# Distance attention: a step's logarithm and exponential in two spans of eight units instead of three spans of four, four and eight

## The chip, the cores and the metric

The kernel runs on one core of a Trainium2 chip. The metric is the device time of one execution in microseconds (us); several executions are timed and their median is given. PE is TensorE (matrix products), ACT is ScalarE (activations), DVE is VectorE, POOL is GpSimd, SP issues most of the DMAs.

## The reference

The program is a two-layer transformer on one sequence of 2048 tokens and 128 channels. The first attention layer takes more than half of the time and is the only part that the change touches. Its weights come from distances between queries and keys, not from their dot products:

```python
def _cdist(Q, K):
    q2 = jnp.sum(Q * Q, axis=-1)
    k2 = jnp.sum(K * K, axis=-1)
    qk = jnp.einsum('hbtd,hbsd->hbts', Q, K)
    d2 = q2[..., :, None] + k2[..., None, :] - 2.0 * qk
    return jnp.sqrt(jnp.maximum(d2, 0.0))
...
W = jnp.power(EPS + _cdist(Q, K), -P_POW)            # EPS 1e-4, P_POW 2, 16 heads of 64
W = W / (EPS + jnp.sum(W, axis=-1, keepdims=True))
A = jnp.einsum('hbts,hbse->hbte', W, V)
H = G * A
```

A feed-forward layer with weights rounded to four bits, a causal attention with rotary positions and a feed-forward layer in frequency space follow.

## The kernel before

**Steps and units.** Distance attention walks 32 steps: eight pairs of heads, and for each pair four blocks of 512 queries. A step has 16 units, one for each 128 keys. A unit is a tile of 128 keys by 1024 numbers (512 queries for each of the two heads). Units are numbered through, 512 in all, and unit u lives in slot u mod 24 of a ring in SBUF called weights.

**What a unit goes through.** PE computes its scores (four products, lines 543 and 544). DVE scales and clips them into the ring (`clip`, line 757). ACT takes the square root in place (line 604), then the logarithm of root plus EPS (line 611), then the exponential of minus twice that (line 613), which gives the weight. POOL adds the 16 weight tiles of a step to a running sum (lines 651 and 655), and PE multiplies the weights with the values (`mix`, line 559).

**Batches on ACT.** Square root and logarithm/exponential need different tables on ACT, each change of table being an ACT_TABLE_LOAD (lines 598 and 605). So ACT takes a whole step as one batch: load, roots of 8, 4 and 4 units (ROOTS), load, and then spans (SPANS) in each of which a logarithm is followed by its exponential. The first step is cut into batches of 4, 4 and 8 units (BATCHES), and the last step's spans have a list of their own, LAST_SPANS.

**Order around it.** All engines run a fixed program and meet by counting semaphores. In a slot for unit c of step s, PE computes the scores of that unit, then mixes the unit 23 places back (LAG), then runs a side piece of that slot, if there is one. One of the pieces is D (`total`, line 487), in slot 4: PE sums POOL's totals of step s-2 over the keys, so it waits until POOL has added all 16 units of that step. DVE does the clips in the same order, with the evictions of the pieces between them; `clip(g)` overwrites the ring slot of unit g-24 and waits until that unit has been both mixed and added. The roots of a step wait for the clips of its first 8, 12 and 16 units.

**Who sees a span end.** The exponential of a span raises the semaphore weighed by the number of its units. POOL and PE wait for it in pieces of four units (PIECE, `weights_there`).

```python
def weights_there(u):
    if u >= TOTAL - PIECE:
        return u + 2 if u % 2 == 0 else None
    return u + PIECE if u % PIECE == 0 else None
```

Of the kernel before, what the change touches and what calls it, by code (L numbers as in the profile page):

```python
# [100 lines left out]
def distance_attention(nc, ctx, x, xnT, constants, x_in, pairs_in, pairs_out, table_in, k_store, fp4_in, fp4_out, next_moments):  # L101
# [21 lines left out]
    ROOTS = {4: (4,), 8: (4, 4), 16: (8, 4, 4)}  # L123
    BATCHES = (4, 4, 8) + (16,) * (STEPS - 1)
    PIECE = 4
    SPANS = {4: (4,), 8: (4, 4), 16: (4, 4, 8)}
    LAST_SPANS = (4, 4, 4, 2, 2)

    head_w = sb("head_w", [P, 2, PW])
# [456 lines left out]
    def _(act):  # L586
# [9 lines left out]
        for batch in BATCHES:  # L596
# [8 lines left out]
            act.preload_act_table_set(LOG_EXP_SET)  # L605
            for span in LAST_SPANS if first + batch == TOTAL else SPANS[batch]:
                w = weights[:, first % RING:first % RING + span, :]
# [1427 lines left out]
def run(nc, x_in, pairs_in, pairs_out, pair_table_in, identity_in, rows_in, gate_in, up_in, down_in,  # L2035
        causal_in, causal_out, rotary_in, masks_in, minus_in, dft_in, freq_in, out):
    with ExitStack() as ctx:
        x = ctx.enter_context(nc.sbuf_tensor("x", [P, TILES, E], F32))
        xnT = ctx.enter_context(nc.sbuf_tensor("xnT", [P, T], F32))
        k_store = nc.dram_tensor("k_store", (2, P, 2, 2, T), F32).ap()  # L2040
        fp4_in = [gate_in.rearrange("p c e -> p (c e)"), up_in.rearrange("p c e -> p (c e)"), down_in]
        fp4_store = [nc.dram_tensor(f"fp4_store{n}", t.shape, F32).ap() for n, t in enumerate(fp4_in)]
        minus_identity = ctx.enter_context(nc.sbuf_tensor("minus_identity", [P, P], F32))
        identity = ctx.enter_context(nc.sbuf_tensor("identity", [P, P], F32))
        bias_rows = ctx.enter_context(nc.sbuf_tensor("bias_rows", [P, 3, E], F32))
        moments = ctx.enter_context(nc.sbuf_tensor("moments", [P, TILES, 2], F32))
        constants = [(identity[:, :], identity_in), (bias_rows[:, :, :], rows_in), (minus_identity[:, :], minus_in)]
        with ExitStack() as stage:
            distance_attention(nc, stage, x, xnT, constants, x_in, pairs_in, pairs_out, pair_table_in, k_store, fp4_in,
                               fp4_store, moments)  # L2050
        with ExitStack() as stage:
            fp4_feed_forward(nc, stage, x, fp4_store, identity, moments)
        with ExitStack() as stage:
            layer_norm(nc, stage, x, xnT, identity, "ln2")
        with ExitStack() as stage:
            causal_attention(nc, stage, x, xnT, causal_in, causal_out, rotary_in, masks_in, minus_identity, identity,
                             bias_rows[:, 1, :])
        with ExitStack() as stage:
            layer_norm(nc, stage, x, xnT, identity, "ln3")
        with ExitStack() as stage:  # L2060
            fourier_feed_forward(nc, stage, x, xnT, dft_in, freq_in, bias_rows[:, 2, :], out)
# [73 lines left out]
```

## Time and profile before

| what | us |
|---|---|
| median of three runs | 2751.89 |
| lowest and highest of them | 2748.76, 2754.17 |
| the profiled execution's own time | 2756.43 |
| its span, from the first instruction to the last | 2754.7 |
| ACT busy in the span | 1896.6 (69%) |
| PE busy in the span | 2477.8 (90%) |
| POOL busy in the span | 1773.6 (64%) |
| DVE busy in the span | 1830.8 (66%) |

Distance attention ends about 1531 us into the span, the rest belongs to the layers after it. Shares of the whole span therefore mix parts with different limits, and the profile is best read by stretches.

### The profile page before, as it was taken

Reading aid. Unit: us, or ns where it says so; the run is one execution under the profiler, and the core shown is the slowest. Engines: PE = TensorE matmul, PEld = TensorE weight load, DVE = VectorE, ACT = ScalarE, POOL = GpSimd, SP = SyncE. Lnnn points to the kernel's source line nnn. Section 1 sums busy time; section 2 is a strip of 40 time slices with the busy share of each in tenths; the row PEclk is TensorE's granted clock in tenths of the full one; section 3 lists DMA queues with packets and bytes.
Section 4 is the critical chain, followed back from the end, with each engine's and each line's share of the span. In section 5 each row is a group of like instructions: output and inputs, shape, how many; then the busy total and the mean of one; then the engine's idle time right before and its main releaser. Section 6 shows DMA issues by size and latency. Waiting matters only on the chain. (4 is left out here: it accounts for less than half of the span.)

```text
span 2754.7 us, 28972 instructions
## 1 busy us (share of the span) xinstructions
PE 2477.8 (90%) x10116; PEld 1187.8 (43%) x10116; DVE 1830.8 (66%) x2560; ACT 1896.6 (69%) x1260; POOL 1773.6 (64%) x805
## 2 busy tenths in 40 slices
PE   5899999998999898999987667889999999999996
PEld 3443434343434343433332343445554545545553
DVE  7877777777777777776695754656656655656542
ACT  4799999999999999999999322233333333434343
POOL 2587777777777777777788232355656565565664
PEclk8999999999999999999999767899999999999997
DMA  4231131221311312212100022213122212212200
GB/s 103 48 86 44 37 90 33 60 64 39 86 36 41 82 37 62 60 38 70 32 12 8 8 69 55 70 31 76 44 56 52 59 41 59 53 46 48 58 12 21
DMA packets 87171, 139.82 MB, mean 51 GB/s; under 512 B 15106, under 2 KB 22786, under 8 KB 87026
## 3 DMA queue, kind: packets, MB, share of 16 engines
q1 hardware_dynamic: 87026, 137.96, 20.3%
q8 instruction: 82, 1.34, 0.2%
q14 instruction: 63, 0.52, 0.1%
HBM read 34.47 MB, written 24.07 MB: 21 GB/s over the span
## 5 line engine op out<-in xcount | busy, mean ns | idle before, releaser
L655 POOL TENSOR_TENSOR da_sums<-da_sums,da_weights 128x1024 f32<-128x1024 f32 x442 | 1060.3, 2399 | 172.5 <-ACT da_weights L613 136.2
L757 DVE TENSOR_SCALAR da_weights<-da_scores 128x1024 f32<-128x1024 f32 x512 | 623.7, 1219 | 214.1 <-PE da_scores L544 213.2
L1739 ACT ACTIVATE ca_weights<-ca_scores 128x512 f32<-128x512 f32 (+3 forms) x640 | 309.7, 532 | 619.8 <-PE ca_scores L1697 352.1
L1843 POOL TENSOR_TENSOR ca_sums<-ca_sums,ca_weights 128x1024 f32<-128x1024 f32 (+3 forms) x264 | 520.5, 1971 | 249.6 <-ACT ca_weights L1739 241.3
L559 PE MATMUL da_mixed<-da_weights,da_values 128*64 128x512 f32 x2048 | 558.6, 627 | 6.1 <-ACT da_weights L613 6.1
L543 PE MATMUL da_scores<-da_q_high,da_k_both 128*128 128x512 f32 x1024 | 513.7, 502 | 13.0 <-DVE da_weights L757 7.3
L1894 DVE TENSOR_REDUCE ca_maxima<-ca_found 128x1 f32<-128x512 f32 (+3 forms) x640 | 367.8, 606 | 176.4 <-PE ca_found L1620 101.8
L611 ACT ACTIVATE da_weights<-da_weights,da_eps 128x4096 f32<-128x4096 f32 (+2 forms) x99 | 465.6, 4703 | 0.4
L613 ACT ACTIVATE da_weights<-da_weights 128x4096 f32<-128x4096 f32 (+2 forms) x99 | 457.8, 4624 | 9.4 <-ACT da_weights L611 0.4
L604 ACT ACTIVATE da_weights<-da_weights 128x4096 f32<-128x4096 f32 (+1 forms) x97 | 450.6, 4705 | 15.7 <-DVE da_weights L757 15.3
L544 PE MATMUL da_scores<-da_q_low,da_k_both 128*128 128x512 f32 x1024 | 414.1, 404 | 0.0
L543 PEld LDWEIGHTS da_scores<-da_q_high,da_k_both 128*128 128x128 f32 x1024 | 198.9, 194 | 328.1 <-issue 250.3
L1712 PE MATMUL ca_mixed<-ca_weights,ca_values 128*64 128x512 f32 (+3 forms) x1280 | 304.9, 555 | 0.0
L1620 PE MATMUL ca_found<-ca_k_both,ca_q_high 128*128 128x512 f32 (+3 forms) x640 | 262.4, 465 | 24.6 <-DMA ca_q_high<-ca_top 19.7
L1695 PE MATMUL ca_scores<-ca_q_high,ca_k_both 128*128 128x512 f32 (+3 forms) x640 | 267.6, 419 | 13.0 <-DMA ca_q_low<-ca_aux 13.0
L1697 PE MATMUL ca_scores<-ca_q_low,ca_k_both 128*128 128x512 f32 (+3 forms) x640 | 235.6, 368 | 0.0
L544 PEld LDWEIGHTS da_scores<-da_q_low,da_k_both 128*128 128x128 f32 x1024 | 200.4, 196 | 60.6 <-issue 36.2
L559 PEld LDWEIGHTS da_mixed<-da_weights,da_values 128*64 128x64 f32 x2048 | 104.4, 137 | 203.7 <-issue 194.8
L651 POOL TENSOR_TENSOR da_sums<-da_weights 128x1024 f32<-128x1024 f32 x32 | 76.3, 2384 | 175.9 <-issue 129.9
L1620 PEld LDWEIGHTS ca_found<-ca_k_both,ca_q_high 128*128 128x128 f32 x640 | 120.2, 197 | 157.4 <-DVE ca_maxima L1894 90.3
L1840 POOL TENSOR_TENSOR ca_sums<-ca_weights 128x1024 f32<-128x1024 f32 x24 | 57.1, 2381 | 189.3 <-ACT ca_weights L1739 183.3
L1593 PE MATMUL ca_side<-xnT,ca_head_w 128*128 128x512 f32 x256 | 139.0, 642 | 21.7 <-DVE ca_rest L1878 9.6
(191 smaller groups left out, 2524.3 us busy)
## 6 DMA issues: line engine op xcount, KB each, us to landing
ca_k_both<-ca_top SPq DMA_DIRECT2D x128, 128.0 KB, 2.4
ca_q_high<-ca_top SPq DMA_DIRECT2D x128, 128.0 KB, 2.4
da_q_high<-da_top SPq DMA_DIRECT2D x124, 128.0 KB
k_store<-da_top SPq DMA_DIRECT2D x112, 128.0 KB
da_k_both<-k_store SPq DMA_DIRECT2D x28, 512.0 KB
ca_k_both<-ca_rest SPq DMA_DIRECT2D x64, 128.0 KB, 2.4
ca_q_low<-ca_rest SPq DMA_DIRECT2D x64, 128.0 KB, 2.4
da_q_low<-da_rest SPq DMA_DIRECT2D x62, 128.0 KB
```

Source lines behind the costliest of these rows:

```text
L543: pe.matmul(out, k_both[:, half, 0, keys], q_high[:, s % 2, half, :], start=True, stop=False)
L544: last = pe.matmul(out, k_both[:, half, 1, keys], q_low[:, s % 2, half, :], start=False, stop=True)
L559: last = pe.matmul(mixed[rows, t % 2, :], values[:, p % 2, c, rows], weights[:, u % RING, half * QB:(half + 1) * QB], start=c == 0, stop=c ...
L604: act.activation(w, w, ACT.Sqrt).then_inc(rooted, root)
L611: act.activation(w, w, ACT.Ln, bias=eps[:, 0:1]).then_inc(logged, 1)
L613: act.activation(w, w, ACT.Exp, scale=-2.0).then_inc(weighed, span)
L655: pool.tensor_tensor(total, total, weights[:, u % RING, :], ALU.add).then_inc(summed, 1)
L757: dve.tensor_scalar(weights[:, g % RING, :], scores[:, g % 2, :], -2.0, 0.0, ALU.mult, ALU.max).then_inc(clipped, 1)
L1620: last = pe.matmul(out[:, 0:many * P], q_high[:, t % SLOTS, h, i * P:(i + 1) * P], k_both[:, p % 2, h, 0, at * P:(at + many) * P], start=T ...
L1739: act.activation(weights[:, g % RING, h, c0:QB], scores[:, k % BANKS, c0:QB], ACT.Exp, scale=SCALE).then_inc(weighed, 1)
L1843: pool.tensor_tensor(total, total, new, ALU.add).then_inc(summed, 1)
L1894: dve.tensor_reduce(maxima[:, t % 2, h, i, at // 4:at // 4 + 1], found[:, n % FINDS, 0:many * P], AX.X, ALU.max).then_inc(found_free, 1)
```

## The change

The entry of SPANS for a batch of 16 units becomes two spans of eight. Batches of 4 and 8 units, the last step and the roots keep their lists, and so do PIECE and the ring.

```diff
     PIECE = 4
-    SPANS = {4: (4,), 8: (4, 4), 16: (4, 4, 8)}
+    SPANS = {4: (4,), 8: (4, 4), 16: (8, 8)}
     LAST_SPANS = (4, 4, 4, 2, 2)
```

The list is read in the loop that writes ACT's program:

```python
for span in LAST_SPANS if first + batch == TOTAL else SPANS[batch]:
    w = weights[:, first % RING:first % RING + span, :]
    first += span
    spans += 1
    act.wait_ge(rooted, first)
    act.activation(w, w, ACT.Ln, bias=eps[:, 0:1]).then_inc(logged, 1)
    act.wait_ge(logged, spans)
    act.activation(w, w, ACT.Exp, scale=-2.0).then_inc(weighed, span)
```

Batches of 16 are steps 1 to 31, and step 31 takes LAST_SPANS, so 30 steps change. The programs of PE, DVE, POOL and SP are the same instruction for instruction; that of ACT loses 60 rows, 1222 before and 1162 now.

ACT in step 1, the first batch of 16 units (L611 is the logarithm, L613 the exponential, 128x4096 is four units and 128x8192 eight), before:

```order
L605 ACT_TABLE_LOAD
L611 ACTIVATE da_weights<-da_weights,da_eps 128x4096 [waits da_rooted]
L613 ACTIVATE da_weights<-da_weights 128x4096 [waits da_logged]
L611 ACTIVATE da_weights<-da_weights,da_eps 128x4096 [waits da_rooted]
L613 ACTIVATE da_weights<-da_weights 128x4096 [waits da_logged]
L611 ACTIVATE da_weights<-da_weights,da_eps 128x8192 [waits da_rooted]
L613 ACTIVATE da_weights<-da_weights 128x8192 [waits da_logged]
L598 ACT_TABLE_LOAD
```

and with the change:

```order
L605 ACT_TABLE_LOAD
L611 ACTIVATE da_weights<-da_weights,da_eps 128x8192 [waits da_rooted]
L613 ACTIVATE da_weights<-da_weights 128x8192 [waits da_logged]
L611 ACTIVATE da_weights<-da_weights,da_eps 128x8192 [waits da_rooted]
L613 ACTIVATE da_weights<-da_weights 128x8192 [waits da_logged]
L598 ACT_TABLE_LOAD
```

The first four activations of four units have become two of eight. The first raise of weighed in a step is now by eight units and comes after a logarithm and an exponential of eight.

POOL in step 2, where a step's sums stand as they do in all later steps; these rows are the same before and with the change:

```order
L651 TENSOR_TENSOR da_sums<-da_weights 128x1024 [waits da_side_full0,da_weighed]
L655 TENSOR_TENSOR da_sums<-da_sums,da_weights 128x1024 [waits da_summed] x2
L655 TENSOR_TENSOR da_sums<-da_sums,da_weights 128x1024 [waits da_summed,da_weighed]
L655 TENSOR_TENSOR da_sums<-da_sums,da_weights 128x1024 [waits da_summed] x3
L655 TENSOR_TENSOR da_sums<-da_sums,da_weights 128x1024 [waits da_summed,da_weighed]
L655 TENSOR_TENSOR da_sums<-da_sums,da_weights 128x1024 [waits da_summed] x3
L655 TENSOR_TENSOR da_sums<-da_sums,da_weights 128x1024 [waits da_summed,da_weighed]
L655 TENSOR_TENSOR da_sums<-da_sums,da_weights 128x1024 [waits da_summed] x3
```

No row moved; each wait on da_weighed asks for four more units, and with the change the first and second of them are met by the same exponential.

## Rows read from the trace of the kernel before

**Rows 1.** The profile's page: ACT's busy tenths in 40 slices of the span.

```profile
ACT  4799999999999999999999322233333333434343
```

**Rows 2.** Waits from 120 to 1488 us: total us, times, longest us.

```profile
PE da_side L487 <- POOL da_sums L655: 89.4, 29, 5.2
...
ACT da_weights L613 <- ACT da_weights L611: 0.4, 1, 0.4
```

**Rows 3.** Timeline of ACT, around one step: start us, us, instruction.

```profile
796.49 7.12 ACT L604 ACTIVATE da_weights<-da_weights 128x4096 f32<-128x4096 f32 x2
...
850.50 3.71 ACT L611 ACTIVATE da_weights<-da_weights,da_eps 128x4096 f32<-128x4096 f32 x1
854.30 3.62 ACT L613 ACTIVATE da_weights<-da_weights 128x4096 f32<-128x4096 f32 x1
857.83 3.70 ACT L611 ACTIVATE da_weights<-da_weights,da_eps 128x4096 f32<-128x4096 f32 x1
...
865.15 7.11 ACT L611 ACTIVATE da_weights<-da_weights,da_eps 128x8192 f32<-128x8192 f32 x1
872.35 7.04 ACT L613 ACTIVATE da_weights<-da_weights 128x8192 f32<-128x8192 f32 x1
879.41 1.28 ACT L598 ACT_TABLE_LOAD   x1
880.71 14.07 ACT L604 ACTIVATE da_weights<-da_weights 128x8192 f32<-128x8192 f32 x3
...
896.08 3.71 ACT L611 ACTIVATE da_weights<-da_weights,da_eps 128x4096 f32<-128x4096 f32 x1
```

**Rows 4.** Timeline of POOL in the same step.

```profile
858.05 2.40 POOL L651 TENSOR_TENSOR da_sums<-da_weights 128x1024 f32<-128x1024 f32 x1 [4.45 <-issue]
860.53 14.81 POOL L655 TENSOR_TENSOR da_sums<-da_sums,da_weights 128x1024 f32<-128x1024 f32 x6
879.47 19.68 POOL L655 TENSOR_TENSOR da_sums<-da_sums,da_weights 128x1024 f32<-128x1024 f32 x8 [4.13 <-ACT da_weights L613]
```

**Rows 5.** Timeline of all engines in the same step: D, and the first mix.

```profile
853.74 1.97 PE L487 MATMUL da_side<-da_sums,da_ones 128*64 128x512 f32 x4 [2.23 <-POOL da_sums L655]
...
862.51 1.08 PE L559 MATMUL da_mixed<-da_weights,da_values 128*64 128x512 f32 x4
```

**Rows 6.** Timeline of POOL in step 1.

```profile
149.87 1.27 POOL L629 TENSOR_TENSOR x<-x,bias_rows 128x512 f32<-128x512 f32 x1 [1.90 <-ACT da_weights L613]
```

**Rows 7.** Timelines in step 3: D, last clip, last root.

```profile
171.98 1.08 PE L487 MATMUL da_side<-da_sums,da_ones 128*64 128x512 f32 x4 [2.81 <-POOL da_sums L655]
...
199.93 1.22 DVE L757 TENSOR_SCALAR da_weights<-da_scores 128x1024 f32<-128x1024 f32 x1 [1.21 <-PE da_scores L544]
...
207.44 3.60 ACT L604 ACTIVATE da_weights<-da_weights 128x4096 f32<-128x4096 f32 x1
```

**Rows 8.** Timelines in step 7: D, last clip, last root.

```profile
352.32 1.97 PE L487 MATMUL da_side<-da_sums,da_ones 128*64 128x512 f32 x4 [2.73 <-POOL da_sums L655]
...
383.20 1.22 DVE L757 TENSOR_SCALAR da_weights<-da_scores 128x1024 f32<-128x1024 f32 x1 [1.21 <-PE da_scores L544]
...
389.78 3.60 ACT L604 ACTIVATE da_weights<-da_weights 128x4096 f32<-128x4096 f32 x1
```

**Rows 9.** Stretches of time: busy us (instructions) by engine, granted clock, DMA share, GB/s.

```profile
172.00:173.00 1.00, 1.00 (x5) 0.19 (x5) 0.00 (x0) 1.00 (x1) 0.00 (x0) 1.00 0.94 330
352.40:354.20 1.80, 1.80 (x4) 0.22 (x4) 0.00 (x0) 1.71 (x2) 0.00 (x0) 0.50 0.76 257
```

**Rows 10.** Timelines: step 28's sums, step 30's last clip and root.

```profile
1380.87 21.24 POOL L655 TENSOR_TENSOR da_sums<-da_sums,da_weights 128x1024 f32<-128x1024 f32 x8 [4.14 <-ACT da_weights L613]
...
1433.47 1.21 DVE L757 TENSOR_SCALAR da_weights<-da_scores 128x1024 f32<-128x1024 f32 x1
...
1438.13 3.61 ACT L604 ACTIVATE da_weights<-da_weights 128x4096 f32<-128x4096 f32 x1
```

**Rows 11.** Timeline of PE in the last step.

```profile
1510.70 3.65 PE L559 MATMUL da_mixed<-da_weights,da_values 128*64 128x512 f32 x16 [3.65 <-ACT da_weights L613]
```

## The prediction

> **What bounds the kernel now.** First the page's slices. ACT stands at 9 from the third slice to the twenty-second, the stretch of distance attention, and at 2 to 4 behind it [rows 1]. So the 69% of the whole span is a mean of a full stretch and a lightly loaded one. Then the waits of that stretch: in 1368 us the only wait of ACT on the list is one of 0.4 us for itself, while PE waited 29 times, 89.4 us in all, in front of D for POOL's sums [rows 2]. ACT is the bound, PE and POOL have room. The timeline of ACT shows it inside a step: from the first logarithm of step 17 to that of step 18, 850.50 to 896.08, are 45.58 us with no gap, in four parts: two spans of four (to 865.15), one span of eight (to 879.41), a table load (to 880.71), three roots and a load [rows 3]. A step costs what ACT needs for it, and what shortens ACT's step shortens the kernel as long as no clip, and so no root, comes too late.
>
> **What is removed.** A span of four takes 857.83 - 850.50 = 7.33 us from start to start (the next 7.32), so the two take 865.15 - 850.50 = 14.65 us [rows 3]. One span of eight takes their place, and its price stands in the same step: 7.20 us from the logarithm's start to the exponential's (872.35 - 865.15) and 7.06 us from there to the load behind it (879.41). But now a logarithm stands behind the first exponential, not a load. What an activation of eight units takes when another that does not depend on it follows is seen on the roots: the three of a step take 14.07 us and the two of four alone 7.12, so the one of eight hands on after 6.95 us [rows 3]. The new span thus takes 7.20 + 6.95 = 14.15 us by the nearest row, or 14.26 if the hand-on is like that to a load. The saving is 0.50 us a step, 0.39 at the least. I take 0.50, since the row of the roots has the same pair of followers; 30 steps give 15.0 us, 11.7 at the low end. No transfer, wait or table load is added on ACT.
>
> The Trainium skill (ScalarE: Activation LUTs, section What ACT_TABLE_LOAD costs) has a logarithm with a pointer bias cost some 280 ns beside its elements, an exponential 186 ns, and neighbours overlap by 93 ns. By it a step saves an estimated 0.37 us and 30 steps 11.2; the row has more because it also holds the pause in which an exponential waits for its own logarithm.
>
> **What comes later.** The first four weights of a step were there 854.30 + 3.62 - 850.50 = 7.42 us after its first logarithm started. Now they come with the second four after 7.20 + 7.04 = 14.24 us, 6.82 later. Who waits for them?
>
> POOL first. It began step 17's sums at 858.05, and after seven sums stood idle for 4.13 us until 879.47 [rows 4]. Beginning 6.82 later it loses that idle time but for the 0.08 us between two sums, and ends its step 6.82 - 4.13 + 0.08 = 2.77 us later. POOL then works 37.05 us of about 45.1 and does not become the bound.
>
> D on PE next. PE already waits for POOL there (2.23 us ahead of 853.74, [rows 5]), so D moves by these 2.77 us. Behind D in the queue of PE stand the scores of slots 5 to 15, and on DVE the eviction of D and then the clips of these slots; all of it moves with D. The first mix of a step stood 8.77 us behind D (862.51 - 853.74). In time from the first logarithm of step 17, D of the following step falls at 899.15 + 0.14 + 2.77 - 850.50 = 51.56; less a shortened step of 45.08 that is 6.48, and the mix behind it at 15.25 finds the weights of 14.24 there. So the late first span adds no wait of its own on PE here, and one below 1 us where PE is quicker behind D.
>
> ACT last, which waits for the clips. The tightest is the clip of slot 15, for which the third root of the step waits. In step 7 it ends at 384.42 and the root starts at 389.78, 5.36 us of room [rows 8]. From this go 0.1 for the hand-over, 2.77 for the late D, and 1.00, since two steps on ACT between that sum and this root have each become 0.50 shorter. 1.5 us stay: no stall, and the full 0.50 is kept in the ordinary steps.
>
> Two places have less. In step 1 POOL also adds bias rows (L629) and idles only 1.90 us between its halves [rows 6], so its end is 6.82 - 1.90 = 4.92 late. D of step 3 follows it, and there the room is 207.44 - 201.15 = 6.29 [rows 7]: 6.29 - 0.1 - 4.92 - 1.00 = 0.27 us. But D there ran in 1.08 us, and PE will now have stood for almost 8 us ahead of it. D in step 7 took 1.97 [rows 8] at a granted clock of 0.50, TensorE's lower level of 1.2 GHz, against 1.00 in step 3 [rows 9]; that is 0.9 more for D, and I estimate as much again for the products behind it. So this one stall lies between 0 and 1.6 us, and I take 1.2. In step 30, DVE's rounding to four bits shares the time: room 1438.13 - 1434.68 = 3.45, late by 6.82 - 4.14 + 0.08 = 2.76 [rows 10], so 3.45 - 0.1 - 2.76 - 1.00 = -0.41. A stall of 0.4 to 2; I take 0.6.
>
> **The end of the stage.** The last step keeps its spans. POOL ends step 30 late, but just before the last step's first weights are there. PE starts the last step some 4 us behind (2.8 and the two shortened steps), and in that step it stood 3.65 us waiting for ACT before one group of mixes [rows 11]. This is cover for nearly all of it, and later groups wait again; without it up to 0.5 us would show. I take 0.
>
> **Sum.** -15.0 + 1.2 + 0.6 = -13.2 us. The profiled execution has 2756.43 (span 2754.7 and 1.7 around it), so 2743.2 for one like it; it lies 4.5 above the median of the runs. From the median 2751.89 the forecast is **2738.7**. With the ends of each term the gain lies between 11.7 - 3.6 - 0.5 = 7.6 and 15.0 - 0.4 = 14.6, that is 2737.3 to 2744.3; with the runs' own scatter of some 3 us I call 2735 to 2745 the range of this case.
>
> **Rivals.**
>
> *The late sums become the bound.* There is a ring of waits over two steps: weights, POOL's 15 sums, D, slots 5 to 15, the last root, load, logarithm and exponential of eight. By rows: 0.13 + 37.05 + 0.14 + 32.10 (D at 352.32 to the clip's end at 384.42) + 0.10 + 3.62 + 1.29 + 14.24 = 88.7 us for two steps, 44.3 a step against ACT's 45.08. It is not the bound, by 1.5 us in two steps. If PE's lower level reached further into the slots behind D, the ring would grow. At +4 us it has 46.3 a step, over the old 45.58: 28 steps would cost 20 us and the kernel be at some 2772. The kernel turns slower by over 0.2% once the ring grows by about 2.9 us. For this speaks that D runs on either level, 1.08 or 1.97; against it, that PE waits about as long ahead of D as before in all steps but one, and that step 7 is already a slow one.
> The Trainium skill (TensorE: Matmul & The Clock Gate, section What's actually happening) puts it so that the throttled state is the default and activity releases it; every wait that the change lengthens counts against it by this rule. I see one, in step 3.
>
> *Half is given back.* The ring grows by 2 us, to 45.35 a step: 28 x 0.27 = 7.6 us go back, 15.0 - 1.8 - 7.6 = 5.6 remain, 2746. This is the edge of no change.
>
> *The change saves nothing*, because something beside ACT sets the pace: 2752. Against it stands a row of waits in which ACT waits for nobody [rows 2]. I see little for it.
>
> **Chances.** The forecast 0.78, half given back or worse but not slower 0.10, late sums as the bound 0.07, nothing saved 0.05. The runs of before spread over 0.2%, 5.5 us, which is about what a measurement can tell from no change. Faster by more than that takes the first case and half of the second, 0.83; slower 0.06, the same 0.11. The range that leaves out no more than 2 in 10 is 2733.5 to 2746.
>
> **What would show it.** In the new profile ACT's step should last 45.08 us (45.19 at the low end), with logarithms of eight 14.15 us apart in each step. POOL should show one idle stretch a step in place of two, of some 8 us. D should start 2.8 us later against ACT's step, with PE waiting 2 to 4 us there as now. ACT should wait for a clip in step 3 (about 1 us) and in step 30, and nowhere else. I am wrong if the last root of ordinary steps shows a wait, or if the step of ACT has not become shorter than 45.2.

## The result and the profile after

The changed kernel takes 2742.57 us (median of five runs, 2740.03 to 2744.73) against 2752.22 (five runs, 2748.76 to 2758.95) for the kernel before: ratio 0.9961, 95% interval 0.9950 to 0.9972. The gain is 9.65 us, the forecast was 13.2. Run again beside other executions of the kernel before it had 2742.35 against 2756.42, ratio 0.9947 (0.9933 to 0.9962). Totals of one kernel scatter by 4 to 10 us, so single waits of one to three us are read from the profile, not from totals.

ACT's timeline of step 17 in the changed kernel answers to [rows 3]:

```profile
846.92 7.13 ACT L611 ACTIVATE da_weights<-da_weights,da_eps 128x8192 f32<-128x8192 f32 x1
854.14 7.04 ACT L613 ACTIVATE da_weights<-da_weights 128x8192 f32<-128x8192 f32 x1
861.08 7.11 ACT L611 ACTIVATE da_weights<-da_weights,da_eps 128x8192 f32<-128x8192 f32 x1
868.28 7.04 ACT L613 ACTIVATE da_weights<-da_weights 128x8192 f32<-128x8192 f32 x1
875.34 1.28 ACT L598 ACT_TABLE_LOAD   x1
...
892.01 7.13 ACT L611 ACTIVATE da_weights<-da_weights,da_eps 128x8192 f32<-128x8192 f32 x1
```

From logarithm to logarithm are 45.09 us, without a gap. The first span takes 861.08 - 846.92 = 14.16 and the second 14.26: an exponential hands on to a logarithm after 6.94 us and to a load after 7.06, as the roots had shown.

POOL in the same step, answering to [rows 4], and D and the first mix on PE, to [rows 5] (the timelines of POOL and PE):

```profile
861.31 2.38 POOL L651 TENSOR_TENSOR da_sums<-da_weights 128x1024 f32<-128x1024 f32 x1 [8.00 <-issue]
863.77 34.62 POOL L655 TENSOR_TENSOR da_sums<-da_sums,da_weights 128x1024 f32<-128x1024 f32 x14
...
853.46 1.97 PE L487 MATMUL da_side<-da_sums,da_ones 128*64 128x512 f32 x4 [2.31 <-POOL da_sums L655]
...
862.27 1.08 PE L559 MATMUL da_mixed<-da_weights,da_values 128*64 128x512 f32 x4
```

The idle time between the two halves is gone, one of 8.00 us is left, and all 15 sums run in one piece. D comes 853.46 - 846.92 = 6.54 us behind the step's first logarithm, where it came 3.24 behind (853.74 - 850.50). PE waits ahead of it as long as before.

The waits of the changed kernel from 124 to 1480 us answer to [rows 2] (total us, times, longest us):

```profile
PE da_side L487 <- POOL da_sums L655: 78.4, 28, 7.1
...
PE da_mixed L559 <- ACT da_weights L613: 4.6, 9, 1.1
ACT da_weights L604 <- DVE da_weights L757: 3.5, 2, 2.2
```

The last row is new: two roots waited for clips. The timelines of DVE and ACT in step 3, and of ACT in step 30, show them at the places of [rows 7] and [rows 10]:

```profile
209.24 1.22 DVE L757 TENSOR_SCALAR da_weights<-da_scores 128x1024 f32<-128x1024 f32 x1 [1.21 <-PE da_scores L544]
...
204.75 3.60 ACT L604 ACTIVATE da_weights<-da_weights 128x4096 f32<-128x4096 f32 x1
210.56 3.62 ACT L604 ACTIVATE da_weights<-da_weights 128x4096 f32<-128x4096 f32 x1 [2.21 <-DVE da_weights L757]
...
1424.81 3.60 ACT L604 ACTIVATE da_weights<-da_weights 128x4096 f32<-128x4096 f32 x1
1429.66 3.63 ACT L604 ACTIVATE da_weights<-da_weights 128x4096 f32<-128x4096 f32 x1 [1.25 <-DVE da_weights L757]
```

How the parts add up, with two borders that all kernels have: the first logarithm of step 1 and that of step 31.

| us | before | changed | changed, again |
|---|---|---|---|
| up to the first logarithm of step 1 | 120.89 | 122.69 | 122.35 |
| from there to that of step 31 | 1367.73 | 1357.01 | 1357.00 |
| behind it | 1266.04 | 1263.25 | 1263.94 |

The middle stretch holds the 30 steps that change and repeats within 0.01 us: -10.7, which is 30 shorter steps (45.58 to 45.10, -14.4) and 2.3 and 1.4 given back in steps 3 and 30. The other two rows are the same program on both sides; over the eight other profiled runs they lie between 120.7 and 122.7 and, but for the experiment with the logarithms first, between 1261 and 1266. The kernel before has one profile alone, so how much of their difference is scatter stays open.

### The profile page after: what moved, and what is told of

The parts are those of the page before. It is cut to its first block and busy times, and to the rows that moved or that the text cites. A ratio compares the mean times of both kernels' runs of the same rounds, so it can differ in the third digit from the quotient of the medians.

```text
span 2742.9 us, 28882 instructions
## 1 busy us (share of the span) xinstructions
PE 2479.9 (90%) x10116; PEld 1188.6 (43%) x10116; DVE 1831.8 (67%) x2560; ACT 1884.8 (69%) x1200; POOL 1773.4 (65%) x805
## 5 line engine op out<-in xcount | busy, mean ns | idle before, releaser
L611 ACT ACTIVATE da_weights<-da_weights,da_eps 128x8192 f32<-128x8192 f32 (+2 forms) x69 | 457.3, 6628 | 0.4
L613 ACT ACTIVATE da_weights<-da_weights 128x8192 f32<-128x8192 f32 (+2 forms) x69 | 451.6, 6545 | 6.6 <-ACT da_weights L611 0.4
```

The lines of the kernel that those rows point to most:

```text
L611: act.activation(w, w, ACT.Ln, bias=eps[:, 0:1]).then_inc(logged, 1)
L613: act.activation(w, w, ACT.Exp, scale=-2.0).then_inc(weighed, span)
```

## The experiments

**What is to be settled.** The theory: a step costs what ACT needs; the change takes 0.48 us from it, and gives back two waits because late sums hold D and with it the last clips. The rivals are named with each run. "Stretch" is the middle row of the table.

**Step 1 keeps its old spans.**

```diff
-            for span in LAST_SPANS if first + batch == TOTAL else SPANS[batch]:
+            for span in LAST_SPANS if first + batch == TOTAL else (4, 4, 8) if first == UNITS else SPANS[batch]:
```

> Step 1 keeps its spans of four, four and eight, steps 2 to 30 have two of eight. Measured from the first logarithm of step 1 to that of step 31; this stretch was 1367.7 us before and 1357.0 with the change, of which 2.6 us are ACT's wait in step 3 and 1.4 its wait in step 30. Theory (the late end of step 1's sums on POOL holds D of step 3, and the last clip of step 3 holds ACT): D of step 3 is back at its old place, the wait in step 3 is gone, step 1 costs 45.6 again and the stretch is 45.6 + 29 x 45.10 + 1.4 = 1354.9. Rival (the wait belongs to the first step that changes, whichever it is): the same wait of about 2.6 us turns up in step 4, and the stretch is 1357.5.

Measured: stretch 1355.4; 2743.01 against 2752.80, ratio 0.9966 (0.9953 to 0.9979). The waits of this kernel:

```profile
ACT da_weights L604 <- DVE da_weights L757: 1.2, 1, 1.2
```

One wait is left, that of step 30; none moved to step 4. Of the 0.5 us over the expectation 0.3 are in step 2, which is 0.3 us longer than its neighbours in the kernel before as well (45.88); I had not set that off.

**POOL's bias rows in step 0.**

```diff
-            if t == 1 and c % 4 == 0:
+            if t == 0 and c % 4 == 0:
                 add_row(c // 4)
```

> All 30 steps have two spans of eight, and POOL adds the four bias rows in step 0, where it idles, in place of step 1. Theory (POOL's extra 5 us in step 1 leave it too little idle time to take up a late start): POOL ends step 1 about 2.8 us late as in the other steps and not 4.8, PE waits ahead of D in step 3 about 3 us and not 7, ACT's wait in step 3 is gone, and the stretch from the first logarithm of step 1 to that of step 31 is 30 x 45.10 + 1.4 = 1354.4 against 1357.0. Rival (the late first span alone makes the wait, the rows do not matter): it stays 1357.0.

Measured: stretch 1355.0; 2743.09 against 2752.80, ratio 0.9965 (0.9952 to 0.9978). D of step 3 on PE's timeline, and ACT's waits:

```profile
172.37 1.97 PE L487 MATMUL da_side<-da_sums,da_ones 128*64 128x512 f32 x4 [3.26 <-POOL da_sums L655]
```

```profile
ACT da_weights L604 <- DVE da_weights L757: 1.2, 1, 1.2
```

PE stands 3.26 us ahead of D in place of 7.06, and step 3's wait is gone although its first span is as late as in the changed kernel. The rows had used up the idle time that takes up a late start in other steps.

**PE kept busy while it waits in step 3.** The products write D's bank, which D then starts anew.

```diff
+            if t == 1:
+                for _ in range(5):
+                    pe.matmul(out, sel_k, xnT[:, 0:QB], start=True, stop=True)
             if t < LAST:
                 pe.wait_ge(summed, (t + 1) * UNITS)
```

> All 30 steps have two spans of eight; while PE waits for POOL ahead of D of step 3 it runs five products of a constant table into D's own bank, about 5.6 us, which D then overwrites. Nothing is faster on POOL, so D starts no earlier. Theory (of ACT's 2.6 us in step 3, 2.7 come from TensorE at its lower level behind the 7 us wait, D 1.98 in place of 1.08 and the clip of slot 15 31.9 us behind D in place of 29.2): D runs in 1.08, the clip comes 29.2 to 29.7 behind it, ACT waits at most 0.4 us in step 3, and the stretch is 1354.4 to 1354.9. Rival (lateness of D alone): the wait stays 2.6 and the stretch 1357.0.

Measured: stretch 1354.95; 2741.09 against 2752.80, ratio 0.9959 (0.9944 to 0.9974). PE's timeline in step 3 of this kernel (its lines stand three further down, so D is L490, and a product has two rows):

```profile
171.06 4.56 PE L479 MATMUL da_side<-xnT,da_table 128*128 128x512 f32 x10
178.17 1.08 PE L490 MATMUL da_side<-da_sums,da_ones 128*64 128x512 f32 x4 [2.55 <-POOL da_sums L658]
179.18 0.50 PE L546 MATMUL da_scores<-da_q_high,da_k_both 128*128 128x512 f32 x1
```

and in the changed kernel:

```profile
178.59 1.98 PE L487 MATMUL da_side<-da_sums,da_ones 128*64 128x512 f32 x4 [7.06 <-POOL da_sums L655]
180.50 0.79 PE L543 MATMUL da_scores<-da_q_high,da_k_both 128*128 128x512 f32 x1
```

Then stretches of the changed kernel behind D, and of this one (the columns of [rows 9]):

```profile
178.60:182.00 3.40, 3.40 (x8) 1.45 (x8) 0.69 (x1) 3.40 (x2) 0.00 (x0) 0.50 0.00 0
182.00:184.30 2.30, 2.30 (x6) 0.29 (x4) 1.69 (x2) 2.30 (x2) 2.13 (x1) 0.50 0.00 0
184.50:189.00 4.50, 4.50 (x16) 2.02 (x18) 2.65 (x4) 4.50 (x1) 4.34 (x3) 1.00 0.01 4
```

```profile
178.20:179.20 1.00, 1.00 (x5) 0.19 (x5) 0.00 (x0) 1.00 (x1) 0.00 (x0) 1.00 0.00 0
179.30:184.00 4.70, 4.70 (x18) 1.92 (x19) 4.21 (x5) 4.70 (x2) 2.23 (x1) 1.00 0.00 0
```

D started as late as in the changed kernel (178.17 and 178.59, with starts 0.4 us apart), and yet ACT did not wait in step 3. With PE idle the granted clock stood at 0.50, 1.2 GHz, for 5.7 us behind D's start; with products in the wait it stood at 1.00. That is what the Trainium skill says (TensorE: Matmul & The Clock Gate, section What's actually happening), that the throttled state is the default and activity releases it; this trace agrees, 0.50 against 1.00 at one and the same lateness. So the late D alone is still within the room, as the 0.27 us of the prediction had it: from D's start to the end of the last clip are 29.2 us (178.17 to 207.42), and without the lower clock there is no wait.

The lower clock alone makes no wait either. Where step 1 keeps its old spans, PE stood only 2.88 us ahead of D of step 3, and the granted clock behind it was 0.50 all the same (PE's timeline and a stretch of that run):

```profile
173.49 1.98 PE L487 MATMUL da_side<-da_sums,da_ones 128*64 128x512 f32 x4 [2.88 <-POOL da_sums L655]
```

```profile
173.50:179.40 5.90, 5.90 (x13) 1.85 (x13) 2.58 (x3) 5.51 (x2) 0.00 (x0) 0.50 0.26 94
```

D to the last clip took 31.9 us there (173.49 to 205.41), as long as in the changed kernel, and ACT did not wait, because D was not late. The wait of step 3 takes both, the late D and the lower clock behind it.

**Rows early, and step 28 with its old spans.** The diff of the rows as above, and in the list `(4, 4, 8) if first == 28 * UNITS`.

> Bias rows in step 0 as in the run with the rows early, and step 28 keeps its spans of four, four and eight. Theory (the wait of 1.4 us in step 30 comes from step 28's sums, which POOL ends late and which D of step 30 waits for): both waits are gone and the stretch from the first logarithm of step 1 to that of step 31 is 45.6 + 29 x 45.10 = 1353.5, the shortest of all. Rival (step 30 waits because DVE's rounding to four bits fills it, whenever D comes): the wait of 1.4 stays and the stretch is 1354.9.

Measured: stretch 1353.8, the shortest; 2742.14 against 2752.80, ratio 0.9960 (0.9946 to 0.9974). The waits of this kernel have no row any more in which a root waits for a clip behind step 1. Step 30's wait came with step 28's late sums, as step 3's came with step 1's. Against the changed kernel 3.2 us are saved in the stretch, which the totals (2742.14 and 2742.57) cannot show.

**Lateness without the saving: spans of eight, four and four.**

```diff
-    SPANS = {4: (4,), 8: (4, 4), 16: (8, 8)}
+    SPANS = {4: (4,), 8: (4, 4), 16: (8, 4, 4)}
```

> Steps 1 to 30 have spans of eight, four and four: as many activations as before, but the first weights of a step come as late as with two spans of eight. It takes the lateness without the saving. Theory: ACT's step is 45.6 as before, D starts 2.8 us later in it, and the only cost is the waits in steps 3 (0 to 1.7 us) and 30 (0 to 1), so the stretch from the first logarithm of step 1 to that of step 31 is 1367.7 to 1370 and the kernel is within 0.2% of before. Rival (the late first span costs something in each step, which eats a part of a larger saving): ACT's step is over 45.8 and the stretch over 1374.

Measured: stretch 1369.85; 2756.70 against 2756.42, ratio 1.0000 (0.9990 to 1.0009). ACT's step (timeline, 853.40 to 898.98):

```profile
853.40 7.13 ACT L611 ACTIVATE da_weights<-da_weights,da_eps 128x8192 f32<-128x8192 f32 x1
...
898.98 7.13 ACT L611 ACTIVATE da_weights<-da_weights,da_eps 128x8192 f32<-128x8192 f32 x1
```

is 45.58 us long, the old length, and the stretch is 2.1 us longer, which are the waits in steps 3 and 30 (2.0 us on the list of waits). Late first weights cost these two waits and nothing in an ordinary step.

**The price of a pair of activations: four spans of four.** The entry is `16: (4, 4, 4, 4)`.

> Steps 1 to 30 have four spans of four: one logarithm and one exponential more than before. Theory (a step costs what ACT needs, and each pair of activations more costs 0.5 us): ACT's step is 45.58 + 0.5 = 46.1, the stretch is 30 x 46.1 = 1383 and the kernel some 15 us slower than before, about 2767. Rival (the gain of the change came from something else than the number of activations): ACT's step stays at 45.6 and the time within 0.2% of before.

Measured: stretch 1381.9; 2769.75 against 2756.42, ratio 1.0049 (1.0034 to 1.0064). ACT's step (timeline):

```profile
858.77 3.71 ACT L611 ACTIVATE da_weights<-da_weights,da_eps 128x4096 f32<-128x4096 f32 x1
...
904.82 3.71 ACT L611 ACTIVATE da_weights<-da_weights,da_eps 128x4096 f32<-128x4096 f32 x1
```

takes 46.05 us. With 6, 8 and 4 activations behind the roots a step has 45.58, 46.05 and 45.10: two more cost 0.47, two fewer save 0.48.

**Logarithms first.** Both logarithms of a step stand ahead of both exponentials:

```diff
+                for span in SPANS[batch]:
...
+                    act.activation(w, w, ACT.Ln, bias=eps[:, 0:1]).then_inc(logged, 1)
+                    pair.append((w, span, spans))
+                for w, span, n in pair:
+                    act.wait_ge(logged, n)
+                    act.activation(w, w, ACT.Exp, scale=-2.0).then_inc(weighed, span)
```

> Steps 1 to 30 run both logarithms of eight ahead of both exponentials of eight, so that the first weights of a step come about 6.8 us later still (21 us behind the first logarithm); ACT has the same four activations and 0.2 us less of waiting between them. Theory (a ring of weights, POOL's sums, D, clips, roots and spans over two steps stands at about 88.7 us against twice 45.10): it grows by 6.8 to 95.5, becomes the bound, ACT waits for clips in nearly every step, a step takes about 47.8, and the kernel is 70 to 80 us slower than with the change, 2812 to 2825. Rival (late weights are hidden by the ring of 24 slots): ACT's step is 44.9 and the kernel 5 us faster than with the change.

Measured: 2894.11 against 2756.42, ratio 1.0498 (1.0480 to 1.0515); stretch 1503.6, 50.1 a step. The direction is that of the theory, but the size is twice its forecast: 152 us over the changed kernel in place of 70 to 80. One step of this kernel on ACT, and the mix on PE that stands in it (timelines; L613 is the logarithm here, L617 the exponential and L770 the clip):

```profile
821.37 14.15 ACT L613 ACTIVATE da_weights<-da_weights,da_eps 128x8192 f32<-128x8192 f32 x2
835.43 13.95 ACT L617 ACTIVATE da_weights<-da_weights 128x8192 f32<-128x8192 f32 x2
...
842.49 1.97 PE L559 MATMUL da_mixed<-da_weights,da_values 128*64 128x512 f32 x4 [6.33 <-ACT da_weights L617]
...
865.94 3.62 ACT L604 ACTIVATE da_weights<-da_weights 128x4096 f32<-128x4096 f32 x1 [4.70 <-DVE da_weights L770]
...
870.88 14.15 ACT L613 ACTIVATE da_weights<-da_weights,da_eps 128x8192 f32<-128x8192 f32 x2
```

PE waits for weights at the first mix in slot 7 (150.1 us in 29 waits) more than for sums at D (47.9 us in 29). That closes another ring, inside one step: the first weights (842.44, from the exponential's start and the 7.01 of the first of the two), the first mix, the slots 8 to 15 that stand behind it on PE, the last clip, root, load, logarithm. 842.44 to 870.88 are 28.4 us, and with the 21.1 that the weights need behind the first logarithm the ring has 49.5, this step's length; on ACT and on PE the long wait of the step stands on this path. D's ring spreads lateness over two steps, this one takes it in each.

## Why the prediction was right, and where not

**ACT as the bound, and the price of the span: right.** Forecast 45.08 us a step, measured 45.10; the hand-on of the exponential 6.95 against 6.94. The bound at 0.39 us a step was not needed. By the Trainium skill (ScalarE: Activation LUTs, section What ACT_TABLE_LOAD costs) a pair of activations fewer saves an estimated 0.37; the trace has 0.48 and decides.

**Lateness through POOL to D: right.** One idle stretch of 8.00 us ("some 8"), D 6.54 us behind the first logarithm (6.48 forecast), the first mix waiting 1.1 us at most (forecast below 1). Ordinary steps lose nothing, as spans of eight, four and four show on their own.

**Step 30: right in kind, 1.25 us in place of 0.6,** inside the stated 0.4 to 2.

**Step 3: the step that failed.** "So this one stall lies between 0 and 1.6 us, and I take 1.2." It was 2.2, outside its bound. The late D was right: 178.59 in the changed kernel against 171.98 before, 4.8 later once the 1.8 us of the later start are taken off, forecast 4.92. Mis-sized was the clock: I took 0.9 us for D and as much again for the products behind it, from a step with a wait of 2.73 [rows 8]. The lower level held for 5.7 us, through the scores and the mix of slot 5. From D's start to the end of the last clip were 31.9 us (178.59 to 210.46) in place of 29.2 [rows 7]: 2.7 us lost where I had taken 1.8. The rows at hand had the better price. In step 7 of the kernel before, after a wait of 2.73, the level held as long (stretches of time):

```profile
352.40:358.60 6.20, 6.20 (x13) 2.14 (x14) 2.77 (x3) 6.11 (x3) 1.95 (x1) 0.50 0.27 94
```

D to the last clip took 32.10 us in that step [rows 8], 2.9 more than in step 3, and I used this 32.10 in the sum of the ring but not here. With it the stall would have come out at 2.9 - 0.27 = 2.7. The run with PE kept busy shows that without the lower clock no stall is left, the run with step 1's old spans that without the late D there is none either.

**The end of the stage: right.** From the first logarithm of step 31 to ACT's first activation of the next layer are 43.6 us (1523.27 less 1479.70; 1532.54 - 1488.61 = 43.9 before), so PE's late start is taken up there.

**The sum.** Forecast -15.0 + 1.2 + 0.6 = -13.2; measured in the stretch -14.4 + 2.3 + 1.4 = -10.7 (each wait 0.1 longer than its row, for the hand-over).

**The rival of the late sums** did not come: the rooms of the ordinary steps held. But its ring was not the only one. I priced D's ring with 1.5 us to spare in two steps. The ring over the first mix has by an estimate 14.24 + 28.4 = 42.6 of 45.10, some 2.5 to spare in one step; the 28.4 are from the run with the logarithms first, where that mix ran at the lower level (1.97 us in place of 1.08), so the spare is rather more. Further off than D's, this ring costs a full us a step for each us of lateness beyond its spare, where D's, over two steps, costs half of one. The prediction did not name it; the experiment with the logarithms first found it.

## What to carry to other kernels

On an engine with no gaps, price a merged instruction by its hand-on to what will stand behind it, and take that from a row where the same kind of follower stands. Then follow what comes later through every engine that waits for it, to the room that is left at the bound, and look for the odd steps in which some other work has already used up that room. Where TensorE waits ahead of such a place, count the lower clock behind the wait as well as the wait, and take its price over the whole path from a step of the kernel before that stood at that level.

## What the runs showed of the hardware

The cost of a wait of TensorE went on behind the wait: 7.06 us idle ahead of D were followed by a granted clock of 0.50 for 5.7 us of full work, 2.7 us in all. Far shorter waits were followed by either level: 2.81 us by 1.00 in step 3 of the kernel before ([rows 7], [rows 9]), 2.73 by 0.50 in its step 7 ([rows 8], [rows 9]), 2.88 by 0.50 in step 3 of the run with step 1's old spans. What decides between the two was not settled. With five products without use in the wait, 4.56 us of them, the clock stood at 1.00 from D's start on, although PE then still stood idle for 2.55 us; this is one profile.
